# Transfers of expert answers without waits for later products, with mask writes between them

### Which function is being tuned?

```python
scores = softmax(xf @ w_router)
expert_weights, top_experts = top_k(scores, 2)
# rows of x are scattered to expert slots (capacity 1024 per expert)
xb = zeros((E * capacity + 1, hs)).at[slot].set(xf[src])[:-1].reshape(E, capacity, hs)
h = gelu(einsum('ech,ehf->ecf', xb, w1))
y = einsum('ecf,efh->ech', h, w2).reshape(E * capacity, hs)
out = zeros((T, hs)).at[src].add(flat_w[order][:, None] * yv)   # yv: y where the slot is valid
return x + gb * (out.reshape(sl, bs, hs) + bias)
```

### What was edited?

The function `behind` and the wait on it are gone, in the plan and in the kernel. GpSimd writes zeros into the four masks behind the four transfers of each of the first 14 units (`RESTED` is 14), and behind the four transfers of each of the last two batches of routed rows; it waits for the last of these writes before it goes on. In the plan the steps of GpSimd with such writes are longer by 1.5 us, and the landing of both kinds of transfer is set to 1.5 us in place of 3.5.

```diff
-LAG, CLOSED = 11, 60
-
-
-def behind(i):
-
-    first = 2 * CT
-    if i < first:
-        return divmod(i, CT)
-    return divmod(min(UNITS * CT - 1, i + max(0, LAG - (i - first) * LAG // (CLOSED - first))), CT)
+
+RESTED = UNITS - 2
...
-            p.step("rt_d", b, work="pool:5 dma:3.5", after=[("rt_b", b), ("rt_v", g), ("rt_w", g), *fills, *apart(b)], rank=rank, chain=chain)
+            p.step("rt_d", b, work=f"pool:{5 if n < NCH - 1 else 6.5} dma:1.5", after=[("rt_b", b), ("rt_v", g), ("rt_w", g), *fills, *apart(b)], rank=rank, chain=chain)
...
-        p.step("send", u, work="pool:5.1 dma:3.5", after=[("ans", u), (("down2", *behind(CT * u + CT - 1)), "pe")])
+        p.step("send", u, work=f"pool:{6.6 if u < RESTED else 5.1} dma:1.5", after=[("ans", u)])
...
+                if b // BPC == NCH - 1:
+                    pause()
+
+            def pause():
+                for mask in (mask_qk, mask_kq, rows_qk, rows_kq):
+                    last = eng.memset(mask[:, :, :], 0.0)
+                last.then_inc(chain.sem, chain.more())
+                w.wait_ge(chain.sem, chain.n)
...
-                    w.wait_ge(*done("down2", *behind(CT * u + m)))
...
+                if u < RESTED:
+                    pause()
```

### What does the profiler show before the change?

One profiled execution on the slowest core, in us unless ns is written; L12 is line 12 of the kernel. 1 busy time (PEld: TensorE's weight loads), 2 busy tenths in 40 slices (PEclk: granted clock), 3 DMA queues, 4 the chain that ended last, 5 costly groups with the idle time before them and its releaser, 6 DMA issues.

```text
span 1011.2 us, 20377 instructions
## 1 busy us (share of the span) xinstructions
PE 923.2 (91%) x7878; PEld 751.9 (74%) x7878; DVE 625.1 (62%) x1989; ACT 569.8 (56%) x965; POOL 276.2 (27%) x380
## 2 busy tenths in 40 slices
PE   5599899989989999999999999999999997999980
PEld 3354555545659988989989899898989986889970
DVE  8978778679449766455654536555455765863325
ACT  4468877776785565455464455545455462754420
POOL 4436540330110221021213222022321103146760
PEclk9789979989999999999999999999999998999995
DMA  5856342454871000000000000000000103013416
GB/s 135 205 142 151 96 128 68 127 140 157 196 172 67 2 1 2 1 1 12 11 1 23 1 17 6 4 20 1 22 1 12 32 22 104 20 56 86 121 41 224
DMA packets 81756, 66.42 MB, mean 66 GB/s; under 512 B 8666, under 2 KB 72184, under 8 KB 81660
## 3 DMA queue, kind: packets, MB, share of 16 engines
q1 hardware_dynamic: 76452, 56.44, 20.7%
q0 software_dynamic: 4320, 8.27, 2.5%
q10 hardware_dynamic: 888, 0.42, 0.1%
HBM read 33.78 MB, written 31.59 MB: 65 GB/s over the span
## 4 chain that ended last, share of the span: by engine, by line
PE 76%; ACT 8%; DVE 8%; SPq 4%; issue 3%; DMA 1%; POOL 0%; POOLq 0%; DVEq 0%; ACTq 0%
PE psum L1466 27%; PE psum L1443 21%; PE psum L1286 4%; PE psum L1224 3%; PE psum L1240 2%; PE psum L1518 2%; DVE maxes L1814 1%; PE psum L1267 1%; SPq L1080 1%; PE psum L1216 1%; PE psum L1194 1%; PE psum L1366 1%; ACT ew L2316 1%; PE psum L1388 1%; PE psum L1345 1%
## 5 line engine op out<-in xcount | busy, mean ns | idle before, releaser
L1466 PEld LDWEIGHTS psum<-ew,big 128*128 128x128 f32 x2560 | 316.6, 191 | 18.8 <-ACT big L2421 2.9
L1466 PE MATMUL psum<-ew,big 128*128 128x128 f32 x2560 | 324.0, 276 | 1.3 <-ACT big L2421 1.3
L2421 ACT ACTIVATE big<-psum,cols 128x512 f32<-128x512 f32 x256 | 174.6, 688 | 178.6 <-PE psum L1443 177.2
L1443 PE MATMUL psum<-parts,q_stack 128*128 128x512 f32 x640 | 220.0, 424 | 1.4 <-ACT big L2336 1.0
L2709 POOL DMA_INDIRECT routed<-big,slot_i x64 | 63.3, 990 | 247.2 <-DVE slot_i L2158 168.8
L1814 DVE TENSOR_REDUCE maxes<-psum 128x4 f32<-128x1024 f32 (+1 forms) x96 | 114.0, 1216 | 23.7 <-PE psum L1240 23.3
L1443 PE MATMUL psum<-parts,k_stack 128*128 128x512 f32 x320 | 125.9, 394 | 0.0
L1969 DVE SCALAR_TENSOR_TENSOR hT<-psum,gates,hT 128x128 f32<-128x128 f32 x256 | 71.9, 343 | 86.5 <-PE psum L1466 86.2
L1443 PEld LDWEIGHTS psum<-parts,q_stack 128*128 128x128 f32 x640 | 104.9, 190 | 11.6 <-ACT big L2336 1.2
L2725 POOL DMA_INDIRECT answers<-hT,to x64 | 62.5, 976 | 61.5 <-DVE hT L2177 38.2
L1443 PEld LDWEIGHTS psum<-parts,k_stack 128*128 128x128 f32 x320 | 60.0, 188 | 13.7
(11 more groups left out here) (403 smaller groups left out, 1537.3 us busy)
## 6 DMA issues: line engine op xcount, KB each, us to landing
q_stack<-q_pieces SPq DMA_DIRECT2D x32, 192.0 KB, 3.5
k_stack<-k_pieces SPq DMA_DIRECT2D x32, 192.0 KB, 4.6
routed<-empty_row SPq DMA_DIRECT2D x4, 1040.0 KB, 12.0
big<-routed SPq DMA_DIRECT2D x16, 260.0 KB, 2.8
answers<-gb_tok SPq DMA_DIRECT2D x4, 1024.0 KB, 10.8
q_pieces<-gb_tok SPq DMA_DIRECT2D x16, 192.0 KB, 2.1
k_pieces<-gb_tok SPq DMA_DIRECT2D x15, 192.0 KB, 2.2
x<-in_L_attn_x SPq DMA_DIRECT2D x4, 512.0 KB, 7.8
```

The source lines that it names most:

```text
L1443: last = eng.matmul(bank(i), w1_part(wp, e)[:, fs], parts[2 * xk + xp][:, :], start=n == 0, stop=n == 2)
L1466: last = eng.matmul(psum[:, i, k * C:(k + 1) * C], hid[:, r, f, k * P:(k + 1) * P], ew2[:, e, f, :], start=f == 0, stop=f == FC - 1)
L2421: eng.activation(hid[:, held("hid", "up", n, e, f), f, :], bank(held("bank", "up", n, e, f)), ACT.Relu, bias=col("L0_ffn_b1", e * FC + f)) ...
```

### What were the times without the change?

| What | Value |
|---|---|
| Median of 3 runs | 1011.98 us (1011.65 to 1013.14) |
| Profiled execution | 1012.92 us, span 1011.2 us |
| TensorE busy | 923.2 us (91%) |
| VectorE busy | 625.1 us (62%) |
| ScalarE busy | 569.8 us (56%) |
| GpSimd busy | 276.2 us (27%) |
| Transfers of answers (64) | 62.5 us on GpSimd, mean 976 ns |
| Transfers of routed rows (64) | 63.3 us on GpSimd, mean 990 ns |

### What happened to the run time?

Slower: a run takes 1.0% more time than it did.

The changed kernel takes 1024.07 us (median of 10 runs, 1021.45 to 1027.72), the kernel before in the same comparison 1013.82 us. The ratio is 1.0102, 95% interval 1.0083 to 1.0121: slower by 1.0%. The profiled execution took 1021.95 us with a span of 1020.2 us, 9.0 us more than the 1011.2 of before.

A forecast was written before the change was run, and what follows sets the result against it. TensorE was taken to bound the kernel from 900 to 981 us, with the end hanging on GpSimd. GpSimd's end at 988.8 - 7.0 (waits) + 18.2 (pauses) = 1000.0 us shifts the tail by +11 us: 1022 us, range 1014 to 1026.

The forecast's parts named there:

- Direction and size: Whole kernel: slower, at a chance of 0.86, with 1022 us predicted.
- the sum: GpSimd from 900.51 us: its end at 988.8, less 7.0 for waits, plus 18.2 for pauses, gives about 1000.0 us.
- That GpSimd saturates and the tail moves whole: From the last routed rows on: GpSimd never idles, TensorE keeps its pace, everything after shifts by +11 us.
- The length of a pause: Four mask writes on GpSimd plus the gap behind them: about 1.3 us, read from the same memsets at kernel start.
- The count of transfers and pauses: GpSimd from the last eight routed rows to the last answer: 64 transfers of 1.27 us and 14 added pauses.
- something that pulls a little back: Before 900 us: a new order of steps may fill some idle time; no size given.
- What the removed waits give: GpSimd's transfers from 900.51 to 988.83 us: taking away waits for later products frees at most 7.0 us.
- The other side: Memsets hide beside descriptors' work or routed rows start much earlier, backlog clears: 1010 us; chance of faster 0.09.

### Why was the prediction right in its outcome, and which steps missed?

**The main cause.** The pauses make the kernel slower: the four mask writes behind a group of four transfers, and the wait for the last write. They stand on GpSimd, whose transfers of answers end last: with the change as it is the kernel takes 1.0102 times the time before, with the same change without its pauses 1.0012 times (0.9991 to 1.0033). A pause of four mask writes costs 1.56 us there, and 13 of them lie between the last routed rows and the last answers; some 10.7 of their 20.3 us fall into time in which GpSimd would have waited, 9.6 us come out at the end. The last transfer starts 17.01 us behind the start of the last answers on VectorE, a distance called the lag here; without the pauses it is 7.37 us, and before the change it was 6.43. The 0.9 us between the last two are no pause: in the new order the last two groups of answers come 2.68 us apart in place of 3.63.

**Direction and size: right.** 1022 us was forecast with a range of 1014 to 1026, and 1024.07 measured. By the difference, about +10 us was forecast from 1011.98, and +10.25 measured from 1013.82. That it came so close is in part luck: two terms of the sum were off, with opposite signs, as told below.

**That GpSimd saturates and the tail moves whole: right.** The forecast was that GpSimd goes on without idling from the last routed rows on, and that TensorE keeps its pace. GpSimd's gaps beyond the usual 0.30 us are 1.04 us in all, against 6.9 before the change. The sum gave a group of answers with its pause 6.4 us of GpSimd, and a group 6.8 us of TensorE. GpSimd takes 6.66 us. In the middle of the stretch the groups do come 6.8 us apart (927.39 to 968.11 us in 6 steps), but over the last 13 groups it is 6.45 us on average (902.32 to 979.72 us in 12 steps). So the backlog that the routed rows leave is never worked off: the first of these groups was sent 11.2 us behind the start of its answers, the last but one 10.8 us, where it had been 1.1 before the change. What follows the last transfer took 23.5 us, and 23.3 before. TensorE kept its pace: it was busy for 19.93 us of 20 between 920 and 940 us, and from the first of the last routed rows to the last answers it is 79.7 us, and 79.4 without pauses.

**The length of a pause: too small.** About 1.3 us were taken from the masks' first writing at the start of the kernel, where the next instruction, another kind than a transfer, followed 0.14 us behind the last write. A transfer behind the writes begins 0.77 us after them, and the pause takes 1.56 us. Over 13 pauses that is 3.4 us more.

**The count of transfers and pauses: too large.** 64 transfers and 14 pauses from the first of the last routed rows on were assumed, in the order of before; the new plan sends one more group ahead of them, which left 60 and 13. One transfer group and one pause are 6.7 us less by what they take. The prediction named this only as something that pulls a little back. The two errors had opposite signs, so the total hid part of both: GpSimd's end was forecast at 1000.0 us and came at 997.70 in the profiled execution, whose span grew by 9.0 us where the median time grew by 10.25.

**What the removed waits give: right as room for the pauses, wrong as a gain of their own.** The sum set "at most 7.0 us", the time in which GpSimd waited before the change, to the credit of the removed waits. That room doesn't hang on them. GpSimd had caught up before the end: the last eight transfers started 1.1 us behind their answers, and the last of them was late because a transfer takes 1.28 us and the last two groups of answers came only 3.63 us apart. With the waits alone removed, the lag stayed at 6.44 us (ratio 0.9977, 0.9954 to 1.0001): GpSimd still stood idle for 6.4 us beyond its usual gaps, most of it until an answer was ready. With the pauses put beside the waits in the old order, the pauses took that room too. They are 14 x 1.56 = 21.8 us, and the lag grew by 15.75 us; the kernel took 1.0155 times the time before (1.0110 to 1.0201).

**The other side** was that the writes hide beside the transfers or the backlog clears. Neither happened: the writes start when a transfer ends, and hold up the next one. With pauses of two writes in place of four, 1.04 us each, the kernel lost 0.41% (0.18 to 0.65), and the lag was 10.64 us: 6.37 us less than with whole pauses, whose 13 are 6.8 us longer.

### What carries over to other kernels?

Before work is put onto an engine with a low busy share (27% of the span here), count its work and its idle time from its last late start to the end of the kernel: the idle time there is the budget, and each us beyond it is paid in full if that engine's output is awaited last. A pace only a little faster than that of its supplier works a backlog off slowly: with pauses of two writes, 6.14 us a group against 6.45, the transfers of a group started 10.1 us behind its answers at first and still 4.4 us behind them eleven groups later, which left 3.3 us at the end. And a wait that looks like lost time gives nothing back when the next input isn't there yet: ask what would release the engine without it.

### What did the hardware show beside that?

Behind a mask write for which GpSimd waits, the next indirect transfer began 0.77 us after the last write, with four writes and with two, where one transfer follows the other by 0.30. The first write, in contrast, began just as a transfer ended. No run leaves the wait out, so how much of the 0.77 us is the wait itself isn't shown.

VectorE's cast of 128x4 elements, 0.16 us as a rule and 0.335 at most before the change, took up to 1.86 us when it was under way as GpSimd's writes began. The timeline of the changed kernel:

```profile
910.87 1.86 DVE L2164 CAST to<-big 128x4 int32<-128x4 f32 x1
```

```profile
912.10 0.35 POOL L2711 MEMSET rows_qk<- 128x256 bf16 x1
912.35 0.34 POOL L2711 MEMSET rows_kq<- 128x256 bf16 x1
```

The cast ends at 912.73 us, the last write at 912.69; four more casts of this kernel (1.38, 1.48, 1.43 and 1.68 us) end in the same way, 0.02 to 0.04 us behind a pause's last write. In the two kernels without pauses the longest cast was 0.357 and 0.429 us, and with pauses of two writes 0.420. The Trainium skill (SBUF — State Buffer, "Who interferes with whom") says that VectorE in a two-port mode and GpSimd share one pair of ports as an exclusive lock, and that the one that comes second blocks fully. The trace agrees as far as that the cast lasts until the writes are over. It doesn't settle which came second: this cast starts at 910.87 us, beside the transfer at 910.64 and before the first write at 911.60, and no run shows the mode in which it ran. It costs little here: from the first of the last routed rows to the last answers it is 79.7 us with the pauses and 79.4 without.
